# Ten image rows ahead of the LoRA factors, and the weight scale's chain moved against ScalarE's centrings

## The chip, the cores and the metric

The kernel runs on all eight cores of one Trainium2 chip. Each core takes one image of the batch and the whole filter; the cores exchange nothing. The metric is the device time of the slowest core, in microseconds. Three runs of the kernel before gave 185.56, 185.69 and 186.05 us, so the median is 185.69 us.

Engines are called by their names: TensorE multiplies matrices, VectorE and ScalarE work on rows of numbers, GpSimd sets constants and issues some transfers, SyncE issues the loads and stores.

## The reference

The input x has 8 images of 256 channels and 80 by 80 points. It is normalized in groups of eight channels, convolved 3x3 with a filter to which a product of two low-rank factors belongs, and added to itself:

```
def _L0_conv_ref(x, W0, lora_A, lora_B):
    base_out = _conv(x, W0)                           # W0: 256 x 256 x 3 x 3
    A_kern = lora_A.reshape(RANK, in_ch, K, K)        # RANK = 8
    low = _conv(x, A_kern)
    delta = jnp.einsum('or,brhw->bohw', lora_B, low)
    return base_out + SCALING * delta                 # SCALING = 2.0
def _gn(v, G=32, eps=1e-5): ...                       # (g - mean) / sqrt(var + eps), per group
x = x + _L0_conv_ref(_gn(x), L0_conv_W0, L0_conv_lora_A, L0_conv_lora_B)
```

## The kernel before

The factors' product is added to the filter once (a merge), so that one convolution does both. The convolution is a Winograd transform along the rows: four output rows come from six points, in three pairs of points. Each operand is split into a half-precision high part and a low part, and a product is high by high, high by low and low by high, accumulated in PSUM. There are six units, each a pair of points for the upper or the lower half of the image. Channels come in two blocks, c = 0 and c = 1.

**Order.** Each engine runs a list written out by hand; semaphores tie the lists together. Nothing is scheduled when the program is built. SyncE issues, in this order: the first quarter of block 0's image (20 rows), the three transfers of the factors, the rest of block 0's image, the four pieces of the filter, and block 1's image. They are on one queue.

**The front.** TensorE runs 16 idle products on zeros, and then the factors' products (`DELTA_ORDER`, L1103: ten of them, eight with 512 columns and two with 256, called delta 0 to 9 here). Behind the sixth stand two small products that sum the block's statistics over a group (`group_sum`, L1089; `SUMS_BEHIND` says where). Behind the tenth stand one product that sums the squares of filter and factors over the partitions (the norm product, L1108), eight more idle products (L1113), and the convolution (L1121). VectorE adds each delta to the filter (`merge`, L693, in `MERGE_ORDER`), and it makes from the norm product the one scale by which the filter is rounded (`take_w_scale`, L823 to L839: the scale chain). ScalarE takes half of the statistics (`take_stats`, L459 and L464), the squares (`lora_square_sum`, `w_square_sum`, L476), and some of the centrings, which add the negative mean to rows of the image (`centre`, L489). With the scale it rounds the filter into `w_hi` (L606, L609, L501), and it rounds transformed rows into high parts (`round_hi`, L534; `round_first_hi`, L541). VectorE makes the low parts (`round_lo`, L908; `lo_w`, L845) and the transforms (`start_transform`, L869; `end_transform`, L887).

**The part saves.** The first two units run by channel block: unit 1 with block 0, unit 0 with block 0, unit 0 with block 1, unit 1 with block 1 (`FRONT`). Unit 1's sums of block 0 fill all eight PSUM banks, so ScalarE saves them to SBUF (`save_part`, L552, four of them) before unit 0's first products may write there:

```
if (s, ci) == (0, 0) and w is w_hi and hl + g == 0:
    pe.wait_ge(part_saved, n + 1)
```

In ScalarE's list the saves stand behind the statistics' identity of block 1's third quarter (`take_stats(1, 1, amid_stats)`), and ScalarE goes through its list in order.

Of the kernel before, what the change touches and what calls it, by code (L numbers as in the profile page):

```python
# [38 lines left out]
SUMS_BEHIND = 6  # L39
MERGE_ORDER = ((0, 0), (0, 1), (0, 3), (1, 3), (1, 4), (0, 4), (0, 2), (1, 0), (1, 1), (1, 2))  # L40

WARM_BANK, WARM_PRODUCTS, WARM_COLS = 6, 8, 256
# [84 lines left out]
def build(nc, x, w0t, lora_t, out):  # L127
# [3 lines left out]
    with ExitStack() as ctx:  # L131
# [205 lines left out]
        def _(sp):  # L337
# [4 lines left out]

            def load_x(c, which=range(QUARTERS + 1)):


                for n, (half, slot_row, r0, r1) in enumerate(((0, 1, 0, 20), (0, 21, 20, 40), (1, 1, 40, 60),
                                                              (1, 21, 60, 70), (1, 31, 70, 80))):
                    if n not in which:
# [4 lines left out]
            load_x(0, range(1))  # L353
# [5 lines left out]
                         ).then_inc(lora_loaded, 16)  # L359
            load_x(0, range(1, QUARTERS + 1))  # L360
# [91 lines left out]
        def _(act):  # L452
            def take_stats(c, n, between=lambda: None):
# [3 lines left out]
                act.wait_ge(x_loaded[c][q], 16)  # L457
# [33 lines left out]
            def round_w(n):  # L491
                if n < FOLDED:

                    act.wait_ge(merged, (2, 6, 9, 5)[n])
                else:

                    if n < FOLDED + 2 * NC:
                        act.wait_ge(g_added[(n - FOLDED) // NC], 16)
                    else:
                        act.wait_ge(g_ready, (n - FOLDED) // NC - 1)  # L500
# [91 lines left out]
            centre(0, 0, 1)  # L592
            take_root(0)
            for part in range(2):
                w_square_sum(0, part)
            act.wait_ge(scale_ready, 1)
            round_first_hi(1, 0, 0)
            for part in range(2):
                w_square_sum(1, part)
            round_first_hi(1, 0, 1)  # L600
            centre(1, 0, 0)
# [8 lines left out]
            round_w(1)  # L610
            round_hi(1, 0, 1)
            nc.scalar.activation(evac_scale[:], evac_table[:], ACT.Identity, scale=w_power[:]).then_inc(evac_ready, 1)
# [63 lines left out]
        def _(dve):  # L676
# [302 lines left out]
            merge(3)  # L979
            merge(4)  # L980
            take_w_scale()
            merge(5)
            start_transform(1, 0, 1)
            end_transform(1, 0, 1)
            round_lo(1, 0, 0)
            for n in range(2):
                lo_w(n)
            for n in range(6, NC * MERGES):
                merge(n)
# [88 lines left out]
        def _(pe):  # L1078
# [13 lines left out]
            for n, (c, m) in enumerate(DELTA_ORDER):  # L1092
                rows, cols = (2 * RANK, 2 * CH) if m < MERGES - 1 else (RANK, CH)
                if n == SUMS_BEHIND:
# [3 lines left out]
                    group_sum(1, dev_in[:, 0:1], slice(2, 3))  # L1098
                if n >= 8:
# [5 lines left out]

            pe.wait_ge(var_ready, 1)
            pe.wait_ge(squares_ready, 2 * NC + 2)
            nc.tensor.matmul(ps[:, NORM_BANK, NORM_COL:NORM_COL + 2 * NC + 2], ones[:], squares[:],  # L1108
                             start=True, stop=True).then_inc(norm2_ready, 1)
# [23 lines left out]
            for s, ci in FRONT[:3]:  # L1133
                by_point = (s, ci) != (0, 0)
                for g in range(NG):
                    for w, hl in ((w_hi, 0), (w_hi, 1), (w_lo, 0)):
                        for n, (k, co) in enumerate(PRODUCTS):
                            if s == 1 and w is w_hi and hl == 0:

                                pe.wait_ge(merged, ((4, 5, 3, 6), (7, 8, 9, 10))[g][n])  # L1140
# [88 lines left out]
```

## Time and profile before

| | |
|---|---|
| median of three runs | 185.69 us |
| the profiled execution | 185.7 us |
| its span on the slowest core (core 5) | 183.5 us |
| spans of all eight cores | 182.0 to 183.5 us |
| TensorE busy | 171.8 us (94% of the span) |
| VectorE, ScalarE, GpSimd busy | 155.1, 95.5 and 18.4 us |

The page shows one execution on the slowest core. The span runs from the first instruction to the last; 2.2 us of the device time lie outside it. The stretch that the change touches is the first 45 us. In the names of the trace, PE is TensorE, DVE is VectorE, ACT is ScalarE, POOL is GpSimd and SP is SyncE; a row of the timeline is the start in us, the length in us, the engine, line, operation and operands, the number of instructions in the row, and in brackets the engine's idle time before it and what ended that.

### The profile page before, as it was taken

How to read it: one execution, taken by the hardware profiler on the slowest of the kernel's cores; microseconds unless marked ns; L12 is line 12 of the kernel's file. 1: busy time of each engine (PE TensorE's matmuls, PEld its weight loads, DVE VectorE, ACT ScalarE, POOL GpSimd, SP SyncE). 2: the span in 40 equal slices, each digit the busy share in tenths (PEclk: the TensorE clock that was granted, in tenths of full speed). 3: DMA queues.
4: the chain of work that ended last, by engine and by line, in shares of the span. 5: the costliest groups of instructions: out<-in, count | busy, mean ns of one | idle time of the engine just before them, and what ended most of it. 6: DMA issues, size and time to landing. Idle time of an engine off the chain costs nothing.

```text
span 183.5 us, 2374 instructions; the slowest of 8 cores (182.0 to 183.5 us)
## 1 busy us (share of the span) xinstructions
PE 171.8 (94%) x932; PEld 96.9 (53%) x932; DVE 155.1 (85%) x200; ACT 95.5 (52%) x103; POOL 18.4 (10%) x54
## 2 busy tenths in 40 slices
PE   7199899999999999999999999999999999999980
PEld 4133444554555555555555555555555555555570
DVE  3045699999989999989999999998699993988982
ACT  3496898989869759926895196210821022000000
POOL 5000001100200500303060007000000000000000
PEclk9955555999999999999999999999999999999999
DMA  5999998000090394095479803990000098000826
GB/s 170 228 304 322 319 333 287 20 2 0 0 167 8 60 196 88 7 173 103 78 97 159 105 0 53 162 145 2 0 0 0 4 405 310 0 4 0 357 84 274
DMA packets 9514, 23.04 MB, mean 126 GB/s; under 512 B 520, under 2 KB 5648, under 8 KB 9104
## 3 DMA queue, kind: packets, MB, share of 16 engines
q0 software_dynamic: 6576, 7.28, 26.2%
q1 hardware_dynamic: 2928, 15.62, 25.2%
q8 instruction: 7, 0.11, 0.2%
q14 instruction: 3, 0.02, 0.0%
HBM read 9.07 MB, written 6.55 MB: 85 GB/s over the span
## 4 chain that ended last, share of the span: by engine, by line
PE 87%; DMA 4%; DVE 3%; ACT 2%; issue 1%; SPq 0%; POOL 0%; DVEq 0%; POOLq 0%
PE ps L1121 78%; PE ps L1103 9%; DMA prod<-lora_dram 4%; DVE xs L1074 2%; ACT prod L552 2%; PE ps L1089 1%; PE ps L1108 0%; POOL prod L388 0%; ACT w_hi L606 0%; SPq L355 0%; DVEq L131 0%; SPq L356 0%; DVE lora_bound L827 0%; DVE w_inverse L837 0%; DVE w_bound L831 0%
## 5 line engine op out<-in xcount | busy, mean ns | idle before, releaser
L1121 PE MATMUL ps<-u,w_hi 128*128 128x395 f16 (+3 forms) x588 | 104.4, 333 | 0.5 <-ACT w_hi L606 0.3
L1121 PEld LDWEIGHTS ps<-u,w_hi 128*128 128x128 f16 x588 | 57.4, 99 | 43.2 <-issue 1.5
L1121 PE MATMUL ps<-u,w_lo 128*128 128x395 f16 (+3 forms) x294 | 53.6, 329 | 0.0
L1121 PEld LDWEIGHTS ps<-u,w_lo 128*128 128x128 f16 x294 | 28.6, 98 | 20.2
L908 DVE SCALAR_TENSOR_TENSOR u<-t_rows,row_scale,u 128x1600 f16<-128x1600 f32 (+1 forms) x15 | 22.9, 1546 | 3.4 <-ACT u L534 2.5
L580 ACT ACTIVATE prod<-ps,bias,evac_scale 128x800 f32<-128x800 f32 x12 | 11.8, 1014 | 25.4 <-PE ps L1121 25.4
L534 ACT ACTIVATE u<-t_rows,row_scale 128x1600 f16<-128x1600 f32 (+1 forms) x13 | 18.4, 1421 | 3.6 <-DVE t_rows L887 1.8
L1103 PE MATMUL ps<-prod 16*128 16x512 f32 (+1 forms) x20 | 16.2, 994 | 4.0 <-DMA prod<-lora_dram 4.0
L719 DVE BATCH_NORM_STATS2 stats<-xs 128x6 f32<-128x400 f32 x16 | 8.1, 564 | 9.8 <-DMA xs<-x_dram 9.8
L869 DVE SCALAR_TENSOR_TENSOR common<-xs 128x1600 f32<-128x1600 f32 (+2 forms) x13 | 15.3, 1178 | 0.2 <-ACT xs L489 0.2
L1103 PEld LDWEIGHTS ps<-prod 16*128 16x128 f32 (+1 forms) x20 | 6.1, 325 | 12.2 <-issue 5.7
L489 ACT ACTIVATE xs<-xs,neg_mean 128x1600 f32<-128x1600 f32 (+4 forms) x7 | 10.7, 1542 | 3.2 <-DVE neg_mean L758 2.3
L578 ACT ACTIVATE prod<-ps,evac_scale 128x800 f32<-128x800 f32 x4 | 3.7, 922 | 14.4 <-PE ps L1121 14.4
L934 DVE SCALAR_TENSOR_TENSOR xs<-prod,xs 128x800 f32<-128x800 f32 x12 | 11.1, 983 | 0.0
L966 DVE TENSOR_TENSOR xs<-prod,xs 128x1600 f32<-128x1600 f32 x6 | 10.7, 1818 | 0.1
L1074 DVE SCALAR_TENSOR_TENSOR xs<-ps,evac_scale,xs 128x400 f32<-128x400 f32 (+2 forms) x20 | 9.4, 542 | 0.8 <-PE ps L1121 0.8
L1064 DVE SCALAR_TENSOR_TENSOR xs<-ps,evac_scale,xs 128x800 f32<-128x800 f32 x8 | 7.9, 1045 | 1.6 <-PE ps L1121 1.5
L442 POOL DMA_DIRECT2D common<-xs x4 | 6.8, 1832 | 21.5 <-ACT common L519 21.5
L894 DVE SCALAR_TENSOR_TENSOR t_rows<-common 128x800 f32<-128x800 f32 x8 | 7.9, 987 | 0.8 <-DMA common<-xs 0.7
L887 DVE SCALAR_TENSOR_TENSOR t_rows<-xs,common 128x400 f32<-128x400 f32 (+2 forms) x9 | 8.1, 897 | 0.3
L897 DVE SCALAR_TENSOR_TENSOR t_rows<-common 128x800 f32<-128x800 f32 x8 | 7.9, 982 | 0.0
L845 DVE SCALAR_TENSOR_TENSOR w_lo<-w_full,w_scale,w_hi 128x768 f16<-128x768 f32 x8 | 7.7, 1008 | 0.0
(102 smaller groups left out, 124.1 us busy)
## 6 DMA issues: line engine op xcount, KB each, us to landing
xs<-x_dram SPq DMA_DIRECT2D x6, 800.0 KB, 14.2
out_dram<-xs SPq DMA_DIRECT2D x3, 1600.0 KB, 6.0
common<-xs POOLq DMA_DIRECT2D x4, 800.0 KB, 10.3
xs<-x_dram SPq DMA_DIRECT2D x4, 400.0 KB, 17.3
prod<-spare POOLq DMA_DIRECT2D x4, 400.0 KB, 4.8
w_full<-w0t_dram SPq DMA_DIRECT2D x2, 768.0 KB, 15.1
prod<-spare POOLq DMA_DIRECT2D x2, 768.0 KB, 8.0
out_dram<-xs SPq DMA_DIRECT2D x1, 800.0 KB, 3.6
```

The lines of the kernel that those rows point to most:

```text
L489: nc.scalar.activation(rows, rows, ACT.Identity, bias=neg_mean[:, c:c + 1]).then_inc(act_centred, 1)
L534: nc.scalar.activation(flat(u[:, s % 2, c, 0, tiles_of(g)]), flat(t_rows[:, c, tiles_of(g)]), ACT.Identity, scale=row_scale[:, c:c + 1]).t ...
L580: nc.scalar.activation(dst, src, ACT.Identity, scale=evac_scale[:, j:j + 1], bias=bias[:, SHARE_OF[j], co:co + 1]).then_inc(prod_ready, 1)
L719: nc.vector.bn_stats(stats[:, c, at:at + 2, :].rearrange("p n k -> p (n k)"), quarter(c, q)[:, piece * PIECE:(piece + 1) * PIECE]).then_in ...
L869: nc.vector.scalar_tensor_tensor(out=both_points(common[:, c, tiles], k), in0=two_rows(half, c, near, tiles, k), scalar=scalar, in1=two_ro ...
L887: nc.vector.scalar_tensor_tensor(out=both_points(t_rows[:, c, tiles], k), in0=two_rows(half, c, 0, tiles, k), scalar=A2 * B2, in1=both_poi ...
L908: nc.vector.scalar_tensor_tensor(out=flat(u[:, s % 2, c, 1, tiles_of(g)]), in0=flat(t_rows[:, c, tiles_of(g)]), scalar=row_scale[:, c:c + ...
L934: nc.vector.scalar_tensor_tensor(out=y, in0=plane(part[:, co, :]), scalar=scalar, in1=y, op0=ALU.mult, op1=ALU.add).then_inc(y_done, 1)
L966: nc.vector.tensor_tensor(y, part.rearrange("p c (t w) -> p c t w", w=W), y, ALU.add).then_inc(y_done, 1)
L1074: nc.vector.scalar_tensor_tensor(out=y, in0=src, scalar=evac_scale[:, at + row:at + row + 1], in1=y, op0=ALU.mult, op1=ALU.add).then_inc(y ...
L1103: nc.tensor.matmul(ps[:, DELTA_BANK[n], 0:cols], lora[0:rows, at:at + P], lora_bb[0:rows, 0:cols], start=True, stop=True).then_inc(delta_r ...
L1121: return nc.tensor.matmul(plane(ps[:, bank_of(k, co) + bank, 0:(t1 - t0) * W])[:, :, o0:o1], w[:, ci, UNITS[s][1][k], kw, co * P:(co + 1) ...
```

## The change

- **Image rows.** The first quarter of block 0's image comes in two transfers of ten rows each, the first ahead of the factors and the second behind them. Both count on the same semaphore, so ScalarE's first statistics wait for 32 instead of 16.
- **TensorE.** The group sums stand behind seven deltas instead of six. The idle products ahead of the convolution are 13 instead of 8: six ahead of delta 8, in the norm product's bank and behind the variance, and seven behind delta 9. The norm product stands ahead of delta 9.
- **ScalarE.** The four squares of the filter follow the statistics directly, with the root of the variance behind the first; the two first roundings of the image follow the squares. The centrings of 20 and 22 rows move from ahead of the filter's rounding to behind it.
- **VectorE.** The scale chain stands ahead of merges 3 to 5, and the transform of unit 1's second half behind two low parts of the filter. Two merges change places in `MERGE_ORDER`, and the counts that wait for merges follow.

```
-SUMS_BEHIND = 6
-MERGE_ORDER = ((0, 0), (0, 1), (0, 3), (1, 3), (1, 4), (0, 4), (0, 2), (1, 0), (1, 1), (1, 2))
-WARM_BANK, WARM_PRODUCTS, WARM_COLS = 6, 8, 256
+SUMS_BEHIND = 7
+MERGE_ORDER = ((0, 0), (0, 1), (0, 3), (0, 4), (1, 3), (1, 4), (0, 2), (1, 0), (1, 1), (1, 2))
+WARM_BANK, WARM_PRODUCTS, WARM_COLS = 6, 7, 256
...
+            def load_first_rows(r0, r1):
+                sp.dma_start(xs[:, 0, 0, 1 + r0:1 + r1, :].rearrange("p h w -> p (h w)"), x_v[0, :, r0 * W:r1 * W]
+                             ).then_inc(x_loaded[0][0], 16)
...
-            load_x(0, range(1))
+            load_first_rows(0, QUARTER_ROWS // 2)
             sp.wait_ge(zeros_ready, 1)
...
+            load_first_rows(QUARTER_ROWS // 2, QUARTER_ROWS)
             load_x(0, range(1, QUARTERS + 1))
...
-                act.wait_ge(x_loaded[c][q], 16)
+                act.wait_ge(x_loaded[c][q], 16 if c or q else 32)
...
-                    act.wait_ge(merged, (2, 6, 9, 5)[n])
+                    act.wait_ge(merged, (2, 4, 9, 6)[n])
...
             take_stats(0, 1)
-            centre(0, 0, 1)
+            w_square_sum(0, 0)
             take_root(0)
-            for part in range(2):
-                w_square_sum(0, part)
-            act.wait_ge(scale_ready, 1)
-            round_first_hi(1, 0, 0)
+            w_square_sum(0, 1)
             for part in range(2):
                 w_square_sum(1, part)
-            round_first_hi(1, 0, 1)
-            centre(1, 0, 0)
+            act.wait_ge(scale_ready, 1)
+            for k in range(2):
+                round_first_hi(1, 0, k)
             act.wait_ge(w_scale_ready, 1)
...
             round_w(1)
+            centre(0, 0, 1)
+            nc.scalar.activation(evac_scale[:], evac_table[:], ACT.Identity, scale=w_power[:]).then_inc(evac_ready, 1)
+            centre(1, 0, 0)
             round_hi(1, 0, 1)
-            nc.scalar.activation(evac_scale[:], evac_table[:], ACT.Identity, scale=w_power[:]).then_inc(evac_ready, 1)
             centre(1, 0, 1)
...
-            merge(3)
-            merge(4)
             take_w_scale()
-            merge(5)
-            start_transform(1, 0, 1)
-            end_transform(1, 0, 1)
+            for n in range(3, 6):
+                merge(n)
             round_lo(1, 0, 0)
             for n in range(2):
                 lo_w(n)
+            start_transform(1, 0, 1)
+            end_transform(1, 0, 1)
...
+                if n == 8:
+                    pe.wait_ge(var_ready, 1)
+                    for _ in range(WARM_PRODUCTS - 1):
+                        nc.tensor.matmul(ps[:, NORM_BANK, CH:CH + WARM_COLS], warm[:, 0:P], warm[:, P:],
+                                         start=True, stop=True)
+                if n == NC * MERGES - 1:
+                    pe.wait_ge(squares_ready, 2 * NC + 2)
+                    nc.tensor.matmul(ps[:, NORM_BANK, NORM_COL:NORM_COL + 2 * NC + 2], ones[:], squares[:],
+                                     start=True, stop=True).then_inc(norm2_ready, 1)
...
-                                pe.wait_ge(merged, ((4, 5, 3, 6), (7, 8, 9, 10))[g][n])
+                                pe.wait_ge(merged, ((5, 6, 3, 4), (7, 8, 9, 10))[g][n])
```

How the lists of two engines read before and after, at the places on which the prediction rests (rows of the program's order, with a line, an operation, operands and shape):

ScalarE before, from behind the second statistics to the filter's rounding: `xs<-xs,neg_mean` is a centring, `w_lo,squares<-w_full` a sum of squares, `w_hi<-w_full` the filter's rounding.

```order
L489 ACTIVATE xs<-xs,neg_mean 128x1600
L482 ACTIVATE std<-var 128x1
L476 ACTIVATE w_lo,squares<-w_full 128x1536
L476 ACTIVATE w_lo,squares<-w_full 128x768
L541 ACTIVATE u<-t_rows,row_scale 128x5x80
L476 ACTIVATE w_lo,squares<-w_full 128x1536
L476 ACTIVATE w_lo,squares<-w_full 128x768
L541 ACTIVATE u<-t_rows,row_scale 128x5x80
L489 ACTIVATE xs<-xs,neg_mean 128x1760
L606 ACTIVATE w_hi<-w_full,w_scale 128x256
```

ScalarE in the changed kernel, from the second square on; the numbers of the lines are its own.

```order
L481 ACTIVATE w_lo,squares<-w_full 128x768
L546 ACTIVATE u<-t_rows,row_scale 128x5x80 x2
L609 ACTIVATE w_hi<-w_full,w_scale 128x256
L612 ACTIVATE w_hi<-w_full,w_scale 128x2x256
L506 ACTIVATE w_hi<-w_full,w_scale 128x768
L494 ACTIVATE xs<-xs,neg_mean 128x1600
L615 ACTIVATE evac_scale<-evac_table,w_power 128x14
L494 ACTIVATE xs<-xs,neg_mean 128x1760
L539 ACTIVATE u<-t_rows,row_scale 128x800
L494 ACTIVATE xs<-xs,neg_mean 128x1520
```

Two centrings, of 1600 and of 1760 columns, stood ahead of the filter's rounding and stand behind it now, still ahead of everything up to the part saves.

TensorE before, from the first deltas to the convolution: `ps<-prod` is a delta, `ps<-turn_in` and `ps<-dev_in` are the group sums, `ps<-squares,ones` is the norm product and `ps<-warm` an idle product.

```order
L1103 MATMUL ps<-prod 128x512 x3
L1103 MATMUL ps<-prod 128x256
L1103 MATMUL ps<-prod 128x512 x2
L1089 MATMUL ps<-turn_in,group_ones 128x2
L1089 MATMUL ps<-dev_in,group_ones 128x1
L1103 MATMUL ps<-prod 128x512 x3
L1103 MATMUL ps<-prod 128x256
L1108 MATMUL ps<-squares,ones 128x6
L1113 MATMUL ps<-warm 128x256 x8
```

TensorE in the changed kernel, at the same place.

```order
L1116 MATMUL ps<-prod 128x512 x3
L1116 MATMUL ps<-prod 128x256
L1116 MATMUL ps<-prod 128x512 x3
L1093 MATMUL ps<-turn_in,group_ones 128x2
L1093 MATMUL ps<-dev_in,group_ones 128x1
L1116 MATMUL ps<-prod 128x512
L1106 MATMUL ps<-warm 128x256 x6
L1116 MATMUL ps<-prod 128x512
L1110 MATMUL ps<-squares,ones 128x6
L1116 MATMUL ps<-prod 128x256
L1121 MATMUL ps<-warm 128x256 x7
```

Before, four deltas (three of 512 columns, one of 256) lay between the group sums and the norm product; now two of 512 columns and six idle products do.

## Rows read from the trace of the kernel before

**Rows 1.** Spans and mean granted TensorE clock by core

```profile
core 1: 183.3 us, clock 0.931
```

**Rows 2.** Chain of waits of core 5, in order of time: start, us, what

```profile
2.12 6.52 DMA prod<-lora_dram
...
45.12 129.81 PE ps L1121 x765
```

**Rows 3.** Timeline of ScalarE, core 5, from first statistics to part saves

```profile
7.25 1.54 ACT L459 ACTIVATE u<-xs 128x1600 bf16<-128x1600 f32 x1 [5.01 <-DMA xs<-x_dram]
...
16.68 0.19 ACT L464 ACTIVATION_READ_ACCUMULATOR u<-xs,stats 128x1 f32 x1
19.18 1.63 ACT L489 ACTIVATE xs<-xs,neg_mean 128x1600 f32<-128x1600 f32 x1 [2.32 <-DVE neg_mean L758]
...
23.62 1.47 ACT L476 ACTIVATE w_lo<-w_full 128x1536 bf16<-128x1536 f32 x1
...
25.09 0.83 ACT L476 ACTIVATE w_lo<-w_full 128x768 bf16<-128x768 f32 x1
...
26.46 1.75 ACT L489 ACTIVATE xs<-xs,neg_mean 128x1760 f32<-128x1760 f32 x1
28.44 0.51 ACT L606 ACTIVATE w_hi<-w_full,w_scale 128x256 f16<-128x256 f32 x1 [0.23 <-DVE w_scale L839]
...
30.71 0.96 ACT L534 ACTIVATE u<-t_rows,row_scale 128x800 f16<-128x800 f32 x1 [0.33 <-DVE t_rows L887]
...
38.81 0.96 ACT L534 ACTIVATE u<-t_rows,row_scale 128x800 f16<-128x800 f32 x1 [0.56 <-DVE t_rows L887]
...
41.68 3.38 ACT L552 ACTIVATE prod<-ps,evac_scale 128x800 f32<-128x800 f32 x4 [0.39 <-PE ps L1121]
```

**Rows 4.** Timeline of ScalarE, core 1: filter's rounding and part saves

```profile
29.25 0.51 ACT L606 ACTIVATE w_hi<-w_full,w_scale 128x256 f16<-128x256 f32 x1 [0.22 <-DVE w_scale L839]
...
42.02 3.36 ACT L552 ACTIVATE prod<-ps,evac_scale 128x800 f32<-128x800 f32 x4
```

**Rows 5.** Timeline of SyncE's queue, core 5: issue of the filter's third piece

```profile
6.59 0.69 SPq L340 DMA_DIRECT2D w_full<-w0t_dram  x1
```

**Rows 6.** DMA issues, core 5, 7.25 to 7.9 us: KB, us from issue to landing

```profile
w_full<-w0t_dram SPq DMA_DIRECT2D x1, 768.0 KB, 16.6
```

**Rows 7.** Timeline of TensorE, core 5

```profile
20.11 6.48 PE L1103 MATMUL ps<-prod 16*128 16x512 f32 x8
26.52 0.59 PE L1108 MATMUL ps<-squares,ones 128*128 128x6 f32 x2
26.97 1.87 PE L1113 MATMUL ps<-warm 128*128 128x256 f16 x8
29.09 5.94 PE L1121 MATMUL ps<-u,w_hi 128*128 128x400 f16 x24 [0.25 <-ACT w_hi L606]
...
43.00 4.83 PE L1121 MATMUL ps<-u,w_hi 128*128 128x400 f16 x24
...
49.70 4.23 PE L1121 MATMUL ps<-u,w_hi 128*128 128x400 f16 x24
```

**Rows 8.** Timeline of VectorE, core 5, around the scale chain

```profile
26.04 1.08 DVE L693 SCALAR_TENSOR_TENSOR w_full<-ps,w_full 128x512 f32<-128x512 f32 x2
...
28.25 0.15 DVE L839 TENSOR_SCALAR w_scale<-w_inverse 128x1 f32<-128x1 f32 x1
28.33 0.42 DVE L693 SCALAR_TENSOR_TENSOR w_full<-ps,w_full 128x256 f32<-128x256 f32 x1
28.67 0.98 DVE L869 SCALAR_TENSOR_TENSOR common<-xs 128x800 f32<-128x800 f32 x1
...
30.59 1.04 DVE L908 SCALAR_TENSOR_TENSOR u<-t_rows,row_scale,u 128x800 f16<-128x800 f32 x1
31.55 1.94 DVE L845 SCALAR_TENSOR_TENSOR w_lo<-w_full,w_scale,w_hi 128x768 f16<-128x768 f32 x2
```

**Rows 9.** Stretches, core 5: length, busy by engine, granted clock, DMA share, GB/s

```profile
31.00:33.00 2.00, 2.00 (x9) 0.97 (x8) 2.00 (x3) 2.00 (x3) 1.46 (x2) 0.65 0.42 169
```

More of the change, by code:

```diff
@@ L1104, in _ @@
                                  start=True, stop=True).then_inc(delta_ready, 1)
[L1106 to L1109, printed above, removed]
             pe.wait_ge(merged, 3)
```

## The prediction

> **What bounds the kernel now.** I read the chain of waits first, because it says which stretch sets the end. From 45.12 us to the last outputs it is TensorE alone, 765 products without a wait that anything else ended [rows 2]. The change touches nothing after that point, so it is worth what it does to 45.12 and no more. Just ahead of it the chain lies in ScalarE's part saves: unit 1's sums fill all PSUM banks, and unit 0's first products wait for them one by one. The question is therefore when ScalarE reaches its saves and when TensorE reaches the products that follow them. On core 5 the two meet almost at the same time: ScalarE stood ready 0.39 us before the first sum was finished [rows 3], and TensorE began the next block at 43.00 but took 4.83 us for 24 products that take 4.23 where nothing waits [rows 7]. On core 1 ScalarE did not wait at all: it came to the saves at 42.02 and was the later one [rows 4]. So ScalarE has 0.39 us to spare on one core and nothing on the other.
>
> Then I read each engine's timeline over the first 45 us, to see how each one gets to that meeting. TensorE: second group sum done about 20.11, four deltas (6.48 us), the norm product at 26.52, eight idle products, the convolution at 29.09 [rows 7]. ScalarE: statistics 7.25 to 16.87, then 2.32 us of idleness until the mean is known, a centring of 1.63 us, squares and roundings, a centring of 1.75 us at 26.46, and the filter's rounding at 28.44, released by the scale after only 0.23 us of waiting [rows 3].
>
> **The change part by part.**
>
> *Image rows and factors.* The factors' last piece landed at 8.64 (2.12 + 6.52) [rows 2], behind the first quarter of the image, on which ScalarE started at 7.25 [rows 3]. With ten rows ahead instead of twenty the factors land earlier, by nothing at the least and by about half of that quarter's way at the most (7.25 / 2, some 3.6 us); I take 2, since the factors' own transfers stay. The second ten rows now land behind the factors: after as many bytes as the factors did before, hence at about 8.6, between 7.2 (no later than before) and 9.0 (a transfer as slow as the first, 6.4 us from its own issue at 2.6). ScalarE's statistics, 9.6 us from start to end, end at 18.2 instead of 16.87. The group sums then start within 0.3 us of where they did, because the seventh delta and the later statistics take up what the earlier factors give. Nothing gained here.
>
> *Squares.* They move ahead of the centring, into the 2.32 us of idleness, but the filter's pieces set their end. The third piece was issued at 6.59 and landed 16.6 us later, at 23.2 [rows 5, 6]; the bytes ahead of it in the queue are the same after the change. Its square started at 23.62 before, only 0.4 us after the landing; two squares behind it take 1.47 + 0.83 + 0.19 us [rows 3]. So the last square ends at 25.6 at the earliest, and before at 26.0. Between 20 and 25.6 ScalarE will stand idle twice for filter pieces.
>
> *Norm product.* On TensorE it has ahead of it, from the second group sum on, two deltas of 512 columns (6.48 us are 3.5 such widths and some overlap, about 1.8 each) and six idle products (1.87 / 8 = 0.234 each, 1.4 in sum) [rows 7]: 20.1 + 3.6 + 1.4 = 25.1, and 0.3 to 0.6 later with the later sums and a wait for the first merge. Squares and TensorE are thus both ready about 25.7; before the norm product stood at 26.52. It gains 0.85 us. From the norm product to the filter's rounding VectorE needs what it needed, 28.44 - 26.52 = 1.92 us, since the two merges ahead of the scale chain are gone and the engine is free in time: the rounding starts at 27.6. The least gain is 0 (28.44), the most 1.2 (all of the spread that the cores' landings show, about the norm product at 25.3).
>
> *The centrings.* This is the term that decides. From the filter's rounding to the saves ScalarE needed 41.68 - 0.39 - 28.44 = 12.85 us on core 5, of which it waited 0.33 and 0.56 us for transformed rows: 11.96 us of work [rows 3]. On core 1 it was 12.77 us, some 11.9 of work with the same two waits [rows 4]. The two centrings of 1.63 and 1.75 us come into this stretch, 3.2 us net of the 0.1 by which successive instructions overlap. Before they lay in idle time, the first beside the wait for filter pieces and the second beside the scale chain; that cover is gone, and behind the rounding there were only 0.89 us of waits to fill. One wait stays: the rows of unit 1's second half come from VectorE after three merges, a low rounding, two low filter parts and two transforms, 0.34 + 0.54 + 0.34 + 0.96 + 1.86 + 1.0 + 1.0 us behind the scale's 0.08 [rows 8], 6.1 us after the start of the scale's last step. ScalarE arrives there 5.5 us after it: 0.19 to the rounding, 1.94 for the rounding's three instructions (28.44 to 30.71 less the wait), 3.2 for the centrings and 0.2 for a small table. That is 0.6 us of waiting (bounds 0 and 0.9). In sum 11.96 + 3.2 + 0.6 = 15.8 us: the saves can start at 27.6 + 15.8 = 43.4 instead of 41.68 on core 5, 1.7 us later. On core 1 it is 29.25 - 0.85 + 15.7 = 44.1 against 42.02, 2.1 us later.
>
> *TensorE until then.* The convolution has to wait for five merges in place of four, and two of them now follow the scale: 0.34 + 0.54 us after its 0.08. It starts at about 28.6 instead of 29.09. Half of this is lost again while the clock is low: the profile grants 0.65 of the clock on average from 31 to 33 us, so it rises to 2.4 GHz inside that stretch [rows 9], and the 24 first products take 5.94 us instead of 4.23 [rows 7]. The six idle products ahead of delta 8 can do nothing for that, as a delta of sixteen rows, a norm product and another delta follow them and the deltas ran at the low clock; the seven others end where the eight ended. Block 0 of unit 1 then ends at 42.6 to 42.8, 0.2 to 0.5 us earlier, and TensorE stands until the first save is done at 44.3. The products of the second, third and fourth sum follow the saves at their pace. So the whole gain of the front ends in a wait.
>
> *The sum.* The stretch from 45.12 on starts later by what the saves are late: 1.7 us on core 5, whose span is the longest, and 2.1 us on core 1, whose 183.3 us are next to it [rows 1]. That gives 185.2 and 185.4 us of span, and the slowest core decides. With the 2.2 us outside the span, and the profiled execution's 185.7 as near as nothing to the median of 185.69, this is 187.4 to 187.6; I say 187.4, since both the wait of 0.6 us and the gain of 0.85 us have more room on the good side. Later stretches have their statistics from the same ScalarE list and shift with it.
>
> **The rivals.**
>
> *The front's gain counts.* ScalarE finds time for the centrings after all, comes to the saves by 41.3, and TensorE's earlier start comes through: 0.25 to 0.85 us faster, about 185.1. It decides where ScalarE's path from the rounding takes under 13.7 us; for that nearly all of the 3.2 us would have to fall into waits, and the rows show 0.89 us of them. For it speaks only that landings of filter pieces differ between cores by about a microsecond. 7%.
>
> *Nearly no change.* The filter's pieces land early and the wait for unit 1's rows vanishes: rounding at 27.2, saves at 42.3, 0.3 to 0.6 us later than now, 186.1. 10%.
>
> *The clock falls in the gap.* TensorE would stand 1.5 us and then three times 0.3 us around 43 to 46 us. If the clock fell to 1.2 GHz there, it would cost again what the low start costs, 5.94 - 4.23 = 1.7 us: 189.1. Against it: the gaps of 0.6 us at the same place leave no low stretch now, the following 24 products take 4.23 us [rows 7]. The Trainium skill describes this as a mode of its own (TensorE: Matmul & The Clock Gate, section "A second HAM failure mode: psum-queue depth-cycling"): short idle times between groups of products, caused by PSUM banks that are not free, are enough to make the clock swing. By that rule the time would be this rival's; the trace has such waits at this place and does not bear it out. 5%.
>
> *The second ten rows land late.* If they come 2 us behind the factors, the statistics end at 20.2, sums, merges and norm product follow, the rounding starts at 29.5 and the saves at 45.3: 3.6 us later, 189.3. Against it stands that transfers on this queue follow each other by their bytes. The Trainium skill gives each transfer a fixed part of about 2.0 us beside its bytes (DMA: Bandwidth & Descriptors, section "Anatomy of one DMA — SWDGE (gpsimd) path"), there for another issue path; if splitting the quarter paid that in full, this would be the estimate. 3%.
>
> **How the numbers follow.** The forecast, late saves, has 75%, with a range of its own of 186.8 to 188.0 (the bounds of the rounding's gain, 0 to 1.2, and of the wait, 0 to 0.9). Its time is 187.4. The range of 186.2 to 188.4 takes in the better half of the second rival and leaves out the first and the two last. What a measurement of this kernel tells from no change is 0.3%, 0.56 us: below 185.13 is faster, above 186.25 is slower. The first rival is faster, 7%; most of the second is the same, 8%; all else is slower, 85%.
>
> **What would show it.** Right: the filter's rounding near 27.6 on core 5; no idle time of ScalarE ahead of the part saves and these near 43.4; a wait of TensorE of over a microsecond behind block 0 of unit 1, ended by the first save; the last long piece of the chain again near 130 us, now from 46.8. Wrong: part saves that still wait for TensorE, a rounding before 26.5, or a chain that does not pass through the saves. If the granted clock shows 0.50 anywhere between 43 and 50, the third rival holds; if ScalarE's first statistics start after 10, the fourth.

## The result, and the profile after

The changed kernel takes 188.38 us (188.26 to 188.53, 4 runs) against 185.82 us for the kernel before in the same job: ratio 1.0138 [1.0121, 1.0156], 2.56 us slower. The forecast of 187.4 us has the direction; the median lies at the upper edge of its range of 186.2 to 188.4, and 0.4 us above the narrower range of 186.8 to 188.0 that the forecast gave for late saves by themselves. The profiled execution of the changed kernel took 188.29 us, its slowest core is now core 4 with a span of 186.0 us. Three runs of the experiments below, in which cores of a die ran slowly and the time was 212 to 217 us, are left out of the ratios.

Spans and granted clock by core after the change, three of the eight:

```profile
core 1: 185.6 us, clock 0.987
...
core 4: 186.0 us, clock 0.924
core 5: 185.0 us, clock 0.995
```

The chain of waits of core 4 (start, us, what):

```profile
2.33 7.04 DMA xs<-x_dram
...
42.65 1.52 ACT prod L464 x2
44.17 0.82 ACT prod L557
44.99 0.05 issue
45.04 132.95 PE ps L1129 x774
```

The last piece is the one of [rows 2], still without a break; on core 4 it begins with unit 0's first product, and what stands ahead of it is ScalarE's first part save. The chain's first link is the second half of the split image quarter, no longer the factors. On core 5 the chain runs through three of the part saves, and its last piece has the 765 products and the 129.81 us that it had before:

```profile
44.22 2.55 ACT prod L557 x3
46.81 129.81 PE ps L1129 x765
```

ScalarE's timeline on core 5 from the filter's rounding to the saves, which answers to [rows 3]:

```profile
27.75 0.51 ACT L609 ACTIVATE w_hi<-w_full,w_scale 128x256 f16<-128x256 f32 x1 [1.03 <-DVE w_scale L844]
...
29.60 1.61 ACT L494 ACTIVATE xs<-xs,neg_mean 128x1600 f32<-128x1600 f32 x1
...
31.32 1.75 ACT L494 ACTIVATE xs<-xs,neg_mean 128x1760 f32<-128x1760 f32 x1
33.78 0.96 ACT L539 ACTIVATE u<-t_rows,row_scale 128x800 f16<-128x800 f32 x1 [0.72 <-DVE t_rows L892]
...
39.38 1.75 ACT L506 ACTIVATE w_hi<-w_full,w_scale 128x768 f16<-128x768 f32 x2
...
43.41 3.35 ACT L557 ACTIVATE prod<-ps,evac_scale 128x800 f32<-128x800 f32 x4
```

The two centrings now stand between the rounding and the saves; one wait of 0.72 us is left there, and ahead of the saves there is none, where 0.39 us stood before [rows 3]. Rounding to saves takes 15.66 us. The same stretch of core 4, with the first statistics:

```profile
9.46 1.54 ACT L464 ACTIVATE u<-xs 128x1600 bf16<-128x1600 f32 x1 [7.22 <-DMA xs<-x_dram]
...
28.38 0.51 ACT L609 ACTIVATE w_hi<-w_full,w_scale 128x256 f16<-128x256 f32 x1 [1.02 <-DVE w_scale L844]
...
44.08 3.34 ACT L557 ACTIVATE prod<-ps,evac_scale 128x800 f32<-128x800 f32 x4
```

Before the change, core 4 had:

```profile
28.73 0.51 ACT L606 ACTIVATE w_hi<-w_full,w_scale 128x256 f16<-128x256 f32 x1 [0.22 <-DVE w_scale L839]
...
41.49 3.36 ACT L552 ACTIVATE prod<-ps,evac_scale 128x800 f32<-128x800 f32 x4
```

TensorE on core 4 (answers to [rows 7]; the deltas are the 16-row products, the norm product the 6-column one):

```profile
19.20 0.56 PE L1093 MATMUL ps<-turn_in,group_ones 128*128 128x2 f32 x2 [0.96 <-DVE turn_in L759]
...
20.91 2.07 PE L1116 MATMUL ps<-prod 16*128 16x512 f32 x2
22.91 1.46 PE L1106 MATMUL ps<-warm 128*128 128x256 f16 x6
24.46 2.07 PE L1116 MATMUL ps<-prod 16*128 16x512 f32 x2
26.46 0.59 PE L1110 MATMUL ps<-squares,ones 128*128 128x6 f32 x2
...
29.60 5.07 PE L1129 MATMUL ps<-u,w_hi 128*128 128x400 f16 x24
...
45.04 5.85 PE L1129 MATMUL ps<-u,w_hi 128*128 128x400 f16 x24 [2.24 <-ACT prod L557]
```

and on core 5:

```profile
44.37 5.16 PE L1129 MATMUL ps<-u,w_hi 128*128 128x400 f16 x24 [1.00 <-ACT prod L557]
```

Between the two blocks TensorE now stands 2.24 us on core 4 and 1.00 us on core 5, each time ended by the first save. Behind that the cores part. Stretch of 43 to 50 us on both (length, busy by engine PE, PEld, DVE, ACT, POOL, granted clock, DMA share, GB/s):

```profile
core 4: us, PE busy (x) PEld busy (x) DVE busy (x) ACT busy (x) POOL busy (x), PEclk, DMA share, GB/s
43.00:50.00 7.00, 4.96 (x20) 2.43 (x21) 6.39 (x11) 7.00 (x10) 0.00 (x0) 0.76 0.00 0
...
core 5: us, PE busy (x) PEld busy (x) DVE busy (x) ACT busy (x) POOL busy (x), PEclk, DMA share, GB/s
43.00:50.00 7.00, 5.61 (x31) 2.51 (x29) 6.32 (x11) 7.00 (x10) 0.00 (x0) 1.00 0.00 0
```

Cores 1, 2, 3, 4, 6 and 7 show 0.76 there, that is, part of the stretch at 1.2 GHz; cores 0 and 5 show 1.00. Before, all eight showed 1.00 there. The idle time ahead of unit 0's first product was 1.95 to 2.35 us on the six, 1.53 and 1.00 us on cores 0 and 5. So the third rival came true on six cores, on top of the forecast and not in its place.

### The profile page after: what moved, and what is told of

It reads as the page before. It is cut to its first block, busy times and chain, and to the rows that moved or that the text cites. A ratio compares the mean times of both kernels' runs of the same rounds, so it can differ in the third digit from the quotient of the medians.

```text
span 186.0 us, 2384 instructions; the slowest of 8 cores (184.9 to 186.0 us)
## 1 busy us (share of the span) xinstructions
PE 173.4 (93%) x937; PEld 97.6 (52%) x937; DVE 155.4 (84%) x200; ACT 95.4 (51%) x103; POOL 18.4 (10%) x54
## 4 chain that ended last, share of the span: by engine, by line
PE 73%; ACT 10%; DVE 8%; DMA 4%; issue 2%; SPq 0%; POOL 0%; DVEq 0%; ACTq 0%; POOLq 0%
PE ps L1129 71%; DMA xs<-x_dram 4%; DVE xs L1078 2%; ACT u L469 2%; ACT u L464 2%; ACT prod L464 2%; ACT prod L474 1%; PE ps L1116 1%; DVE w_full L698 1%; ACT w_hi L506 1%; DVE common L874 1%; ACT xs L494 1%; ACT prod L469 1%; DVE t_rows L892 1%; DVE w_lo L850 1%
## 5 line engine op out<-in xcount | busy, mean ns | idle before, releaser
L1129 PEld LDWEIGHTS ps<-u,w_hi 128*128 128x128 f16 x588 | 58.0, 99 | 44.8 <-ACT prod L557 3.2
L1129 PEld LDWEIGHTS ps<-u,w_lo 128*128 128x128 f16 x294 | 28.6, 98 | 20.2
```

Of the source, the lines that this page charges most:

```text
L1129: return nc.tensor.matmul(plane(ps[:, bank_of(k, co) + bank, 0:(t1 - t0) * W])[:, :, o0:o1], w[:, ci, UNITS[s][1][k], kw, co * P:(co + 1) ...
```

## The experiments

Ratios are to the kernel before, whose median in the three jobs was 186.27, 186.04 and 186.24 us; 1% is 1.86 us. The expectations in us go by the 185.82 us of the result, so they are best read as ratios to that.

| kernel | ratio | rounding | first save |
|---|---|---|---|
| before | 1 | 27.6–29.3 | 40.4–42.0 |
| changed | 1.0138 [1.0121, 1.0156] | 27.1–28.4 | 42.7–44.1 |
| e1, two roundings behind the saves | 1.0024 [1.0007, 1.0040] | 26.9–29.0 | 41.0–43.1 |
| e2, gap filled | 1.0090 [1.0069, 1.0112] | 27.7–28.4 | 43.4–44.1 |
| e3, one image transfer | 1.0203 [1.0175, 1.0231] | 27.5–30.2 | 43.2–45.9 |
| e4, ScalarE's and VectorE's lists alone | 1.0159 [1.0131, 1.0187] | 27.5–29.1 | 43.2–44.8 |
| e5, transfers and TensorE's list alone | 1.0114 [1.0087, 1.0140] | 29.4–30.4 | 42.6–45.0 |
| e6, centrings in the waits | 1.0045 [1.0029, 1.0062] | 27.4–29.8 | 41.6–44.0 |
| e7, both moves | 1.0024 [1.0010, 1.0037] | 28.1–29.4 | 41.8–43.1 |
| e8, both moves, other banks | 1.0029 [1.0014, 1.0044] | 27.7–29.0 | 41.5–42.9 |
| e9, front undone | 1.0189 [1.0172, 1.0206] | 28.2–30.0 | 43.9–45.6 |
| e10, both moves, front undone | 1.0061 [1.0042, 1.0081] | 28.3–29.7 | 42.0–43.8 |
| e11, e10 with a short second lot | 1.0079 [1.0060, 1.0097] | 28.0–29.6 | 41.8–44.1 |

The last two columns are the least and the greatest start over the eight cores, in us, from ScalarE's timelines of one execution each.

**e1: the third and fourth part's roundings behind the saves.** This takes 1.75 us of ScalarE's work off the disputed path and changes nothing else.

```
-            round_w(2)
-            round_w(3)
             round_hi(0, 0, 0)
...
                 for n in range(PRODS):
                     save_part(n)
                 round_hi(0, 0, 1)
+                round_w(2)
+                round_w(3)
```

> The changed kernel with one thing moved: ScalarE rounds the filter's last two ENDS tiles of block 1 (round_w(2), round_w(3), 1.75 us) behind the part saves instead of ahead of them. Theory (ScalarE's lateness at the part saves is the loss, and the clock's fall follows from the gap that it opens): the saves start about 1.7 us earlier, near 41.7 us, TensorE stands for about 1 us instead of 2, the granted clock stays at 1.00 behind 43 us on all cores, and the time is 185.9 us (185.5 to 186.5). Rival (the loss lies in the front, in late statistics or the late start of the convolution): the saves move but the time stays above 187.5.

Measured 186.68 us, 1.0024: the loss falls from 1.38% to 0.24%. ScalarE on core 4:

```profile
38.60 0.95 ACT L539 ACTIVATE u<-t_rows,row_scale 128x800 f16<-128x800 f32 x1
...
41.02 3.38 ACT L557 ACTIVATE prod<-ps,evac_scale 128x800 f32<-128x800 f32 x4
...
45.13 1.77 ACT L506 ACTIVATE w_hi<-w_full,w_scale 128x768 f16<-128x768 f32 x2
```

The roundings stand at 45.13, the saves at 41.02, and no core shows a low clock behind them. Late saves cause nearly the whole loss. As a ratio the band of 185.5 to 186.5 us is 0.998 to 1.004, and the time lies in it. The 0.24% left fit the same cause: the path from the rounding to the saves still takes 14.0 to 14.1 us where it took 12.8 to 13.5 before, and the saves start 0.7 us later than before on the mean of the cores (42.1 for 41.4).

**e2: idle products in TensorE's gap.** The saves stay late; only the gap is filled. The idle products go into unused columns of a bank, and the fourth save waits for them too.

```
+                                if n == 0:
+                                    for _ in range(GAP_PRODUCTS):          # 28, of 112 columns
+                                        idle = nc.tensor.matmul(ps[:, bank_of(1, 1), G_COLS:G_COLS + GAP_COLS], ...)
+                                    idle.then_inc(part_done, 1)
                                 pe.wait_ge(part_saved, n + 1)
...
-                act.wait_ge(part_done, n + 1)
+                act.wait_ge(part_done, n + 1 + (n == PRODS - 1))
```

> The changed kernel with 28 idle products of 112 columns on TensorE between the end of unit 1's block 0 and its wait for the first part save, in columns of PSUM that nothing else uses; the fourth save waits for them. Theory (the wait of about 2 us makes the clock fall, and that costs 0.6 to 0.9 us on six of eight cores, beside the late saves): the saves start where they did, the granted clock shows no 0.50 between 43 and 50 us, the time is 187.6 us (187.3 to 187.9). Rival a (the low clock costs its full price of 1.7 us): 186.7. Rival b (the clock falls for another reason, or its fall costs nothing): 188.4 and low stretches still there or gone without effect.

Measured 188.01 us, 1.0090. TensorE on core 4:

```profile
42.12 1.54 PE L1154 MATMUL ps<-warm 128*128 128x112 f16 x28
44.49 5.16 PE L1130 MATMUL ps<-u,w_hi 128*128 128x400 f16 x24 [0.83 <-ACT prod L558]
```

The saves stayed at 43.4 to 44.1, the granted clock was 1.00 on all eight cores from 43 to 50 us, and the 24 products took 5.16 us where the changed kernel's core 4 took 5.85. Of the loss of 1.38% the fall of the clock is thus 0.5% (0.9 us; 0.2 to 0.8% by the two intervals), and 0.9% stays with the late saves. The expected 187.3 to 187.9 us are ratios of 1.008 to 1.011, and 1.0090 lies among them.

**e3 and e9: what the front is worth.** e3 takes back the split of the image transfer and keeps the seventh delta; e9 takes back both.

```
-            load_first_rows(0, QUARTER_ROWS // 2)
+            load_x(0, range(1))
...
-            load_first_rows(QUARTER_ROWS // 2, QUARTER_ROWS)
...
-SUMS_BEHIND = 7          # e9 alone
+SUMS_BEHIND = 6
```

> The changed kernel with the first quarter of the image in one transfer again, ahead of the factors. Theory (the second ten rows start ScalarE's statistics 1 to 2 us later, but this moves the filter's rounding by little, since squares and the ninth delta set it): statistics start near 7.2 us, factors land near 8.6, the rounding moves by less than 0.4 us, the time is 188.1 us (187.7 to 188.5). Rival (the late second half is the main cause of the loss): 187.2 or less.

> The changed kernel with its front undone: the first twenty rows in one transfer ahead of the factors again, and six delta products, not seven, ahead of the group sums. Theory (the split of the transfer and the seventh delta cancel each other, so that the front is worth nothing on net): group sums at 17.6 to 19.3 us as in both kernels, norm product at 25.4 to 26.6, saves at 43 to 44.5, and the time of the changed kernel, 1.014 of the kernel before (1.011 to 1.017). Rival (the split is worth the 1.2 us that the kernel with one transfer and seven deltas lost): above 1.019. Other rival (the split costs, since statistics start 2 us later): under 1.009.

Both missed their theory: 1.0203 and 1.0189; e9 only just falls short of its first rival's figure. TensorE in e3, core 3:

```profile
9.63 11.46 PE L1115 MATMUL ps<-prod 16*128 16x512 f32 x14 [4.91 <-DMA prod<-lora_dram]
21.02 0.59 PE L1092 MATMUL ps<-turn_in,group_ones 128*128 128x2 f32 x2
```

and in e9, core 3:

```profile
19.20 0.59 PE L1092 MATMUL ps<-turn_in,group_ones 128*128 128x2 f32 x2
...
20.94 3.77 PE L1115 MATMUL ps<-prod 16*128 16x512 f32 x4
24.65 1.46 PE L1105 MATMUL ps<-warm 128*128 128x256 f16 x6
26.04 2.07 PE L1115 MATMUL ps<-prod 16*128 16x512 f32 x2
28.04 0.59 PE L1109 MATMUL ps<-squares,ones 128*128 128x6 f32 x2
```

With the factors late again, seven deltas hold up the group sums (21.02). With six, the sums are back at 19.20, but the delta that was to come ahead of them now stands behind them: 3.77 us where the changed kernel has 2.07, and the norm product comes 8.8 us behind the first sum on every core instead of 7.3. Before the change it was 8.1. So the split pays by letting a seventh delta of about 1.7 us run while TensorE waits for statistics anyway: 0.5% of the time (0.3 to 0.8% by the two intervals), 0.9 us. In front of the saves it is worth more: e9's saves start 1.4 us later than the changed kernel's on the mean of the cores, but its clock fell behind them on core 3 alone.

**e4 and e5: the two halves of the change alone.** e4 is the kernel before with the new lists of ScalarE and VectorE (order, merge order and the counts that go with it); e5 is the changed kernel with those lists of before, which leaves the transfers and TensorE's list.

```
 e4, on the kernel before (ScalarE; VectorE's list likewise):
-            centre(0, 0, 1)
+            w_square_sum(0, 0)
             take_root(0)
...
+            centre(0, 0, 1)
...
+            centre(1, 0, 0)
             round_hi(1, 0, 1)
 e5, on the changed kernel: the same lines the other way
```

> The kernel before with the changed lists of ScalarE and VectorE and the changed merge order and merge counts alone; transfers and TensorE's list are those of before. Theory (the two centrings behind the rounding are the loss, the norm product's move gives 0.7 us back): the rounding starts at 28.4 us as before, the part saves near 44.1, the time is 188.9 us (188.4 to 189.5) with low clock in the gap on several cores. Rival (the image's split or TensorE's list makes the loss): 186.5 or less.

> The kernel before with the image's split and TensorE's changed list (group sums behind seven deltas, idle products in two lots, norm product ahead of delta 9) alone; ScalarE, VectorE and the merge order are those of before. Theory (TensorE's list gains only together with VectorE's: the merge of delta 9 stands ahead of the scale chain there, and delta 9 now follows the norm product): the scale chain waits for that merge, the filter's rounding starts near 29.3 us, 0.9 later than before, the saves near 42.5, and the time is 0.5% above before (0.2 to 0.8%). Rival (the front's gain counts when ScalarE's list is the old one): 0.3% or more faster than before.

e4 came out as expected, 1.0159: these lists alone lose at least about as much as the whole change (the intervals overlap). ScalarE of e4, core 2:

```profile
29.07 0.51 ACT L604 ACTIVATE w_hi<-w_full,w_scale 128x256 f16<-128x256 f32 x1 [1.87 <-DVE w_scale L839]
```

The squares are early, and yet ScalarE waits 1.87 us for the scale: without the new TensorE list the norm product stays where it was, 8.1 us behind the first group sum. TensorE ahead of unit 0 on e4's core 0 and core 1, in this order of cores:

```profile
45.04 6.28 PE L1120 MATMUL ps<-u,w_hi 128*128 128x400 f16 x24 [1.76 <-ACT prod L552]
...
45.03 5.16 PE L1120 MATMUL ps<-u,w_hi 128*128 128x400 f16 x24 [2.74 <-ACT prod L552]
```

Core 0 fell to the low clock (0.81 on average from 43 to 52 us) after 1.76 us of idleness, core 1 held 1.00 after 2.74. So a longer gap is not always the worse one.

e5 lost 1.14%, more than the 0.2 to 0.8% expected. VectorE, core 3:

```profile
28.79 0.42 DVE L698 SCALAR_TENSOR_TENSOR w_full<-ps,w_full 128x256 f32<-128x256 f32 x1 [1.17 <-PE ps L1117]
```

and TensorE, core 3:

```profile
26.94 0.59 PE L1111 MATMUL ps<-squares,ones 128*128 128x6 f32 x2 [0.32 <-ACT w_lo L481]
...
31.05 7.27 PE L1130 MATMUL ps<-u,w_hi 128*128 128x400 f16 x24 [0.77 <-ACT w_hi L611]
```

The old list merges delta 9 ahead of the scale chain, and the new TensorE list computes delta 9 behind the norm product: a wait of 1.17 us, and rounding at 29.4 to 30.4. I had priced that wait and not what followed: the convolution starts late, and its first 24 products take 7.27 us here and 5.77 at the least, where 4.23 is their time at 2.4 GHz and the changed kernel took 4.96 to 6.27. ScalarE then waits 0.20 to 1.71 us for TensorE's sums ahead of the saves. The norm product stands 7.7 us behind the first group sum: it waits for the late squares, 0.32 to 0.50 us on every core. So TensorE's list and the split give half of the way from 8.1 to the changed kernel's 7.3, and the early squares the other half, but only on top of them. The two halves depend on each other; neither is worth having alone.

**e6, e7, e8: can the centrings be placed better?** e6 puts one centring between the two first roundings, in the wait for the scale, and moves another ahead of the rounding of the second half's rows. e7 adds e1's move. e8 adds other PSUM banks for four deltas and for the idle products, so that the convolution's first product waits for two merges instead of five; delta 9 then waits for three instead of two.

```
 e6:
-            for k in range(2):
-                round_first_hi(1, 0, k)
+            round_first_hi(1, 0, 0)
+            centre(1, 0, 0)
+            round_first_hi(1, 0, 1)
...
-            centre(1, 0, 0)
+            centre(1, 0, 1)
             round_hi(1, 0, 1)
-            centre(1, 0, 1)
 e8, further:
-DELTA_BANK = (2, 4, 6, 0, 3, 5, 7, 1, 2, 4)
+DELTA_BANK = (4, 2, 6, 0, 3, 5, 7, 1, 4, 6)
-                    pe.wait_ge(merged, n - 7)
+                    pe.wait_ge(merged, (1, 3)[n - 8])
...
-                                pe.wait_ge(merged, ((5, 6, 3, 4), (7, 8, 9, 10))[g][n])
+                                pe.wait_ge(merged, ((2, 5, 6, 4), (7, 8, 9, 10))[g][n])
```

> The changed kernel with ScalarE's centring of 22 rows (1760 columns, 1.75 us) between the two first roundings, where it stood idle for 0.7 and 1.0 us, and the centring of 19 rows ahead of the rounding of unit 1's second half, where it waited 0.8 us; the rest is the changed kernel. Theory (the loss is what ScalarE does between the filter's rounding and the saves): the rounding moves by less than 0.3 us, the path from it to the saves falls from 15.7 to 14.3 us, the saves start near 42.3 us instead of 43.6, TensorE stands 1.3 us less long, the clock falls on few cores or none, and the time is 1.0055 of before (1.003 to 1.008), against 1.0138 for the changed kernel. Rival (the path does not decide): above 1.011.

> The changed kernel with both moves: the centrings in the waits, as in the run before this one, and the rounding of block 1's last two filter tiles behind the part saves. Theory: ScalarE reaches the saves at 40.6 us or so and waits there for TensorE, as on core 5 of the kernel before; what is left is TensorE's own pace, whose convolution starts near 29.0 as before: 0.999 of before (0.996 to 1.002). Rival (the later statistics of block 1 now stop unit 0's second block): 1.005 or more, with a wait of TensorE for rounded rows near 56 us.

> The run before this one with other PSUM banks for deltas 0, 1, 8 and 9 (and the second lot of idle products in bank 2), so that the convolution's first product waits for two merges instead of five and starts 0.65 us after the filter's rounding instead of 1.22. Theory (with ScalarE early, TensorE's start counts): block 0 of unit 1 starts 0.5 us earlier and ends 0.3 to 0.5 us earlier, the time is 0.997 of before (0.994 to 1.000), below both kernels. Rival (the start is lost in the low clock or in later merges): no difference to the run before this one.

e6 came out as expected in time, 1.0045: with 1.75 us of centring in the wait, the path takes 14.2 us, most of the loss is gone and no core's clock falls in the gap. Only the rounding moved more than the 0.3 us allowed, 0.5 us later on the mean of the cores. e7 and e8 missed: 1.0024 and 1.0029, not under 1. ScalarE in e7, core 4:

```profile
35.42 0.96 ACT L539 ACTIVATE u<-t_rows,row_scale 128x800 f16<-128x800 f32 x1 [0.91 <-DVE t_rows L892]
...
40.71 0.96 ACT L539 ACTIVATE u<-t_rows,row_scale 128x800 f16<-128x800 f32 x1 [1.05 <-DVE t_rows L892]
...
43.09 3.36 ACT L557 ACTIVATE prod<-ps,evac_scale 128x800 f32<-128x800 f32 x4
```

What is taken off ScalarE turns into waits for VectorE's rows (0.91 and 1.05 us), so that the two moves do not add: the path is 13.7 us on core 4, against 14.2 in e6 and 14.1 in e1. e8 did not start the convolution earlier. In e7 and in e8 it starts 3.14 to 3.18 us behind the norm product on every core, and in the changed kernel too: that is delta 9 and the seven idle products on TensorE itself, and not the merges.

**e10, e11: the front under both moves.** e10 is e7 with the front undone; e11 further has two idle products instead of seven ahead of the convolution.

```
 e11, further:
-            for _ in range(WARM_PRODUCTS):
+            for _ in range(WARM_PRODUCTS - 5):
```

> The kernel with both moves of ScalarE's work (centrings in the waits ahead of the roundings, the roundings of the third and fourth parts behind the saves), and the front undone too. Theory (the front is worth nothing, and VectorE's rows for ScalarE's transforms and TensorE's first block pace what is left): as the kernel with both moves, 1.002 of the kernel before (0.9995 to 1.005). Rival (the late statistics of the split transfer set the start there): group sums and roundings 0.3 to 0.6 us earlier and 0.9975 (0.996 to 0.999), the first version under the kernel before.

> The same kernel with two idle products instead of seven in the second lot, ahead of the convolution. Both theories: the convolution starts 0.5 to 1.2 us earlier, at 27.8 to 29.0 us. Theory (ScalarE's path of transforms, with its two waits for VectorE's rows, sets the saves): saves within 0.3 us of the kernel with the whole lot, and a time within 0.15% of it. Rival (TensorE's first block sets the saves): the saves and the end come 0.4 to 0.8 us earlier, a ratio 0.3% under it; unless TensorE's clock then rises later for want of the products, which would show as a granted clock of 0.50 beyond 32 us and a longer first block.

e10 missed both its figures: 1.0061. Undoing the front costs 0.4% here as it cost 0.5% in e9, for the same reason (the norm product is again 8.8 us behind the first sum); my idea that the late statistics of the split set the start is refuted. In e11 TensorE on core 5 shows the exception that was named beside its rival:

```profile
28.71 0.61 PE L1120 MATMUL ps<-warm 128*128 128x256 f16 x2
29.92 6.94 PE L1128 MATMUL ps<-u,w_hi 128*128 128x400 f16 x24 [0.60 <-DVE w_full L697]
```

The convolution starts at 29.92 instead of 30.81 in e10, but 0.62 us of that is an earlier norm product in this execution; behind the norm product it gains 0.25 us on every core, not the 0.5 to 1.2 expected, because it now waits 0.60 us for a merge. Its first 24 products take 6.94 us instead of 6.36; from 33 to 36 us the granted clock averages 0.59 instead of 0.64. The two ratios overlap, so the five idle products fewer gain or lose nothing that these runs tell. Fewer idle products together with e8's banks, against both limits at once, were not tried. None of these versions beats the kernel before; e1 and e7 come nearest, 0.24% above it.

## Why the prediction came out as it did

**The centrings (right).** Path from rounding to saves 15.8 us predicted; 15.66 on core 5, 15.70 on core 4, and 15.65 to 15.76 on all eight. Rounding on core 5 at 27.6 predicted, 27.75 measured; saves at 43.4 predicted, 43.41 measured; first product of unit 0 at 44.3, measured 44.37. The wait for transformed rows was 0.72 us for 0.6. e1 and e6 show that this path is the cause.

**The sum (right for the path, without the clock).** On core 5 the last piece of the chain starts at 46.81, where 46.8 was the sign, and the span is 185.0 us for 185.2. The latest saves were predicted at 44.1 on core 1, and 44.08 is the latest, but on core 4, which the prediction had not worked out. There the path grew by 2.94 us (12.76 to 15.70) and the rounding gained only 0.35, so the saves came 2.59 us later. That the worst core's number was met on another core than the one it was worked out for is luck.

**The range.** The bounds that the forecast's own range names add up to more than it: a rounding that gains nothing and a wait of 0.9 us make about 188.5 us, a gain of 1.2 and no wait about 186.5, where the prediction has 186.8 to 188.0.

**The gain at the norm product (right behind the sums, uneven by core).** 0.85 us predicted; by core it is 0.12 to 1.42, on core 4 0.35, in one execution of each kernel. Counted from the first group sum it is 0.82 to 0.90 us on every core (8.1 to 7.3); the rest is where the sums themselves stood, from 0.58 us earlier to 0.73 later. The prediction let the squares and TensorE arrive together, and both are needed: e4 and e9, with early squares and without the whole front, gain nothing at the norm product, and e5, without early squares, gets half.

**"Nothing gained here" (the step that failed in the front).** The group sums did stay where they were on core 5 (18.36 to 18.56), and statistics began at 8.1 to 9.5, at most 0.5 us beyond the bound of 9.0. But the term was judged at the sums and not at the norm product, where the delta that has already run is missing from the queue. Its worth is 0.5% (e9). In the forecast this gain was counted all the same, under the norm product's "two deltas"; so the sum did not suffer, only the account of it.

**Convolution and block 0 (start nearly right, end wrong).** Start 28.6 predicted, 28.97 on core 5; its block 0 ended at 43.4, later than before and not at 42.6 to 42.8. That shortened core 5's gap to 1.00 us; the saves were later in any case.

**The clock in the gap (the step that failed in the sum).** The sum counted nothing for a fall of the clock between 43 and 50 us, and 5% were given to it. It fell on six cores, the sign that was named for the third rival. The argument against it took gaps of 0.6 us as evidence for gaps of 1.5 to 2.4 us; those rows did not reach that far. The rival's price was overstated: 1.7 us predicted. From the first save to the last 765 products it is 3.40 us on cores 0 and 5, and 3.99 to 4.31 on the six (on core 4 45.04 + 132.95 - 129.81 - 44.08 = 4.10), so the fall cost 0.6 to 0.9 us; e2 gives 0.9. The 24 products of core 4 take 1.62 us more than the 4.23 of an undisturbed group, near the full price, but on core 5 they take 0.93 us more at the full clock, as they wait for saves; so about 0.7 us is left. That the waits hide the rest is worked out from these rows, not tested by itself. The Trainium skill (TensorE: Matmul & The Clock Gate, section "A second HAM failure mode: psum-queue depth-cycling") tells of a kernel that went through the PSUM banks in turn, in which frequent short idle times between groups of products made the clock swing. The trace after the change agrees in so far as an idle time at a PSUM hand-over came before the fall on those six cores; here it was one wait of about 2 us and one fall, and e2 shows that work in the gap prevents it.

So the missing 1.0 us between 187.4 and 188.4 is mainly that low stretch: without its 0.7 us core 4 would have a span of 185.3 us, and the time would be 187.6, an estimate from these rows. On core 4 the later saves (2.59 us) and the low stretch (0.7) add to 3.3 us, and the last products end 3.3 us later; its span grew by 2.8 (183.2 to 186.0), since the last store landed in 2.7 us instead of 3.2. The other rivals failed: the front's gain was not passed on as a whole, the second ten rows came when expected, and the time is far from no change.

## What to carry to other kernels

Work that "only fills idle time" has a price where it lands: before moving it, look for the next place at which another engine waits for this one, here the saves that free PSUM, and count every microsecond between. A product that is moved ahead shortens everything behind it on its engine, so judge it where that engine's list next holds up another engine, here at the norm product, and not only at the next wait. And when a forecast opens a gap in TensorE's work that the trace has not shown in that length, price the lower clock as part of the likely case, and work it out for every core.

## What the runs showed of the hardware that was not expected

The granted clock does not simply follow the length of a gap. In the changed kernel, e3, e4 and e9 together, the 14 cores that stood 1.76 to 2.35 us ahead of unit 0 all fell to 1.2 GHz. Those that stood 1.53 us or less held 2.4 GHz, and so did the four that stood longest: 2.74 and 2.65 us (cores 1 and 6 of e4), 2.48 and 2.52 us (cores 3 and 7 of e3). These four also had the shortest first 24 products of the convolution, 4.78 to 4.90 us. Why the longest gaps spared the clock was not found. 28 small idle products (1.54 us) in the gap held the clock on all eight cores.

At the other end, the first 24 products of the convolution took from 4.79 us (from 31.46, e3, core 3) to 7.27 us (from 31.05, e5, core 3). The start alone does not set how long they stay at the low clock; what does was not traced.
